# Expert tiles in groups of two with short lags, and routing scores from the residual sum

**Trace summary.** The page is one execution under the profiler, slowest core; times in us unless marked ns, Lnnn a source line. Parts: engine busy times, 40 slices in busy tenths (PEclk is TensorE's granted clock), DMA queues, the critical chain, the costliest instruction groups (busy, mean ns, idle before and its releaser), DMA issues.

```text
span 225.6 us, 4528 instructions
## 1 busy us (share of the span) xinstructions
PE 187.6 (83%) x1068; PEld 157.1 (70%) x1068; DVE 154.2 (68%) x647; ACT 125.2 (56%) x353; POOL 102.2 (45%) x133
## 2 busy tenths in 40 slices
PE   6589999999998999999999589986986699993000
PEld 2467888888896888899898589775865478882000
DVE  0457666688889889789887885999885527776000
ACT  2016657457673775865786444455643447887200
POOL 6001331222354324765717143436677635777760
PEclk9999999999999999999999957999697969999555
DMA  4961449500630501613301172115666675732210
GB/s 123 353 224 48 142 129 349 174 0 3 247 128 3 186 0 46 242 55 97 135 1 51 54 199 84 51 49 168 180 195 249 190 214 147 220 122 74 87 42 0
DMA packets 21225, 28.56 MB, mean 127 GB/s; under 512 B 3117, under 2 KB 16942, under 8 KB 21072
## 3 DMA queue, kind: packets, MB, share of 16 engines
q1 hardware_dynamic: 17168, 19.34, 27.3%
q0 software_dynamic: 3456, 8.66, 10.5%
q10 hardware_dynamic: 576, 0.26, 0.6%
HBM read 18.52 MB, written 10.65 MB: 129 GB/s over the span
## 4 chain that ended last, share of the span: by engine, by line
PE 59%; DVE 11%; issue 8%; DMA 6%; SPq 5%; POOL 4%; ACT 3%; DVEq 1%; POOLq 1%; ACTq 0%
PE bank L990 20%; PE bank L1006 13%; PE pair_banks L1040 6%; POOL out L504 4%; PE bank L1117 4%; PE bank L1065 4%; DMA xT_sb<-in_xT 3%; PE bank L1030 3%; PE bank L1050 3%; PE pair_banks L1117 2%; PE bank L1017 2%; SPq L415 2%; DVE ctxn L717 2%; DMA xs<-routed_rows 1%; SPq L416 1%
## 5 line engine op out<-in xcount | busy, mean ns | idle before, releaser
L990 PE MATMUL bank<-wkq,xTs 128*128 128x512 f32 (+1 forms) x198 | 52.3, 400 | 2.5 <-DVE wkq L643 1.5
L504 POOL DMA_INDIRECT out<-o_sb,xs_id x39 | 37.9, 972 | 22.6 <-ACT o_sb L599 15.2
L495 POOL DMA_INDIRECT routed_rows<-x,row_of x32 | 32.6, 1020 | 20.7 <-DVE row_of L779 12.6
L488 POOL TENSOR_TENSOR esum<-esum,ekn 128x256 f32<-128x256 f32 x24 | 20.1, 837 | 48.2 <-ACT ekn L539 48.2
L1117 PE MATMUL bank<-w_sb,xsT 128*128 x128 | 37.2, 418 | 4.7 <-DVE yc L868 2.7
L990 PEld LDWEIGHTS bank<-wkq,xTs 128*128 128x128 f32 x198 | 34.1, 189 | 8.8 <-DVE wkq L643 1.9
L567 ACT ACTIVATE ek<-neg_s,neg_max 128x256 f32<-128x256 f32 x32 | 16.3, 509 | 41.5 <-DVE neg_max L679 41.5
L1006 PE MATMUL bank<-ekn,x_sb 128*128 128x256 f32 x128 | 32.6, 380 | 0.5 <-ACT ekn L539 0.3
L1117 PEld LDWEIGHTS bank<-w_sb,xsT 128*128 128x128 f32 x128 | 23.9, 208 | 8.9 <-issue 6.7
L1006 PEld LDWEIGHTS bank<-ekn,x_sb 128*128 128x128 f32 x128 | 23.8, 189 | 5.4 <-issue 1.2
L1040 PE MATMUL pair_banks<-kvd,eT_sb 128*128 128x136 f32 x128 | 21.6, 294 | 3.7 <-DVE ctxn L717 2.8
(11 more groups left out here) (124 smaller groups left out, 318.9 us busy)
## 6 DMA issues: line engine op xcount, KB each, us to landing
xs<-routed_rows SPq DMA_DIRECT2D x39, 132.0 KB, 2.3
xT_sb<-in_xT SPq DMA_DIRECT2D x8, 512.0 KB, 4.5
x_sb<-in_x SPq DMA_DIRECT2D x8, 512.0 KB, 5.0
w_sb<-in_W SPq DMA_DIRECT2D x2, 1024.0 KB, 9.1
routed_rows<-filler SPq DMA_DIRECT2D x8, 132.0 KB
bias_sb<-in_b SPq DMA_DIRECT2D x1, 1024.0 KB, 7.1
out<-o_sb,xs_id POOLq DMA_INDIRECT x39, 2.5
routed_rows<-x,row_of POOLq DMA_INDIRECT x32, 2.6
```

What stands on the lines that cost most here:

```text
L488: pool.tensor_tensor(esum[:, b % 2, :], first_in, ekn[:, t % E_RING, :], ALU.add).then_inc(esum_ready, 1)
L495: pool.indirect_dma_start(out=rows, out_offset=bass.IndirectOffsetOnAxis(ap=row_of[:, t:t + 1], axis=0), in_=x1[:, t, :], in_offset=None, ...
L504: pool.indirect_dma_start(out=out, out_offset=bass.IndirectOffsetOnAxis(ap=xs_id[:, n:n + 1], axis=0), in_=o_sb[:, n % Y_RING, :], in_offs ...
L990: last = pe.matmul(proj_ps[t % 2][:, part, :], xTs[:, t % XT_RING, xi, c, :], wkq[:, wi, c, part, :], start=(xi + wi + c == 0), stop=((xi, ...
```

**Timings so far.**

- median of 3 runs: 227.49 us (225.86 to 230.69)
- profiled execution: 227.29 us, span 225.6 us
- PE busy: 187.6 us (83%)
- VectorE (DVE) busy: 154.2 us (68%)
- ScalarE (ACT) busy: 125.2 us (56%)
- GpSimd (POOL) busy: 102.2 us (45%)
- granted TensorE clock, mean: 0.926

**Reference program.**

```python
def attn(x):                      # x: [4, 1024, 256]
    q = softmax((x @ Wq.T + bq) @ Wfq.T + bfq)
    k = softmax((x @ Wk.T + bk) @ Wfk.T + bfk)
    v = x @ Wv.T + bv
    scores = einsum('bhsd,bhtd->bhst', split(q), split(k))
    return merge((scores / scores.sum(-1)) @ split(v))

def ffn(x):
    idx = argmax(einsum('bsd,td->bst', x, sign(tile_sigs)), -1)
    return (einsum('bsd,tde->bste', x, W) + b)[..., idx, :]   # the chosen expert's row

x = layernorm(x + attn(x))
return layernorm(x + ffn(x))
```

**Change tried.**

- Expert tiles start at step 68 in place of 72. The first 12 go through the later stages in groups of two in place of four, and each stage follows the one before it by fewer steps.
- The scores take the residual sum y in place of the normalised x1. For this the signs are centred once at the start (each expert's mean sign is taken off), so that a row's mean drops out; its positive scale doesn't alter the argmax. Transposes, copy and scores of a pair stand at 6, 7 and 8 steps after its own in place of 9, 10 and 11. The copy stands first in its step on ScalarE.
- Everything that follows the scores (route, ranks, place, counts, tables, scatter of x1) stands three steps earlier.

```diff
-EARLY_SLOT = 72
+EARLY_SLOT = 68
...
+EXPERT_GROUPS = [2] * (PACED // 2) + [4] * 6 + [3]
+EXPERT_GROUP_FIRST = [sum(EXPERT_GROUPS[:g]) for g in range(len(EXPERT_GROUPS))]
+def group_index(n):
+    return max(g for g in range(len(EXPERT_GROUPS)) if EXPERT_GROUP_FIRST[g] <= n)
...
-    _slot = c_slot(group_of(_n)[-1]) + 6 + (_n % GROUP) * (2 if _n < PACED - GROUP else 1)
-    NORM_SLOTS.append(max([_slot] + [other + 1 for other in NORM_SLOTS[-1:]]))
+def save_slot(n):
+    return c_slot(n) + (0 if n < PACED else 1)
+def product_slot(n):
+    return c_slot(n) + (1 if n < PACED else 2)
+def bias_slot(n):
+    return product_slot(n) + 1
+def stats_slot(n):
+    return product_slot(n) + (1 if n < PACED else 2)
+def deviation_slot(n):
+    return stats_slot(group_of(n)[-1]) + 1
 def norm_slot(n):
-    return NORM_SLOTS[n]
+    return deviation_slot(n) + 1 + n - group_of(n)[0]
...
-            return group_slot(g) + 15 + t - GROUP_FIRST[g]
+            return group_slot(g) + 12 + t - GROUP_FIRST[g]
...
             for S in range(SLOTS):
+                for p in pairs.get(S - 7, ()):
+                    save_yT(p)
                 for p in pairs.get(S - 7, ()):
                     deviations(p)
...
-                for p in pairs.get(S - 10, ()):
-                    save_x1T(p)
...
-                for n in tiles_c.get(S - 1, ()):
+                for n in saves_c.get(S, ()):
                     save_xsT(n)
-                for n in tiles_c.get(S - 5, ()):
+                for n in deviations_c.get(S, ()):
...
+            def centre_signs():
+                dve.wait_ge(sign_summed, 1)
+                dve.scalar_tensor_tensor(out=centred[:, :, :], in0=count_ps[:, None, :].to_broadcast([P, 2, X]),
+                                         scalar=-1.0 / E, in1=sign[:, :, :], op0=ALU.mult,
+                                         op1=ALU.add).then_inc(sign_ready, 1)
...
-                for g in groups.get(S - 12, ()):
+                for g in groups.get(S - 9, ()):
                     routing = route(g)
-                for g in groups.get(S - 14, ()):
+                for g in groups.get(S - 11, ()):
                     routing = place(g)
-                if S - 16 in cut_at:
-                    table = tables(cut_at[S - 16])
+                if S - 13 in cut_at:
+                    table = tables(cut_at[S - 13])
...
             def token_transposes(p):
-                pe.wait_ge(x1_ready, 2 * p + 2)
+                pe.wait_ge(y_ready, p + 1)
...
-                        last = pe.transpose(x1T_ps[:, t, c, :], x1[:, 2 * p + t, c * P:(c + 1) * P], ident[:, :])
+                        last = pe.transpose(yT_ps[:, t, c, :], y[:, (2 * p + t) % Y_RING, c * P:(c + 1) * P],
+                                            ident[:, :])
...
-                        last = pe.matmul(score_ps[:, 2 * p + t - GROUP_FIRST[g], :], x1T[:, p % 2, t, c, :],
-                                         sign[:, c, :], start=(c == 0), stop=(c == 1))
+                        last = pe.matmul(score_ps[:, 2 * p + t - GROUP_FIRST[g], :], yT[:, p % 2, t, c, :],
+                                         centred[:, c, :], start=(c == 0), stop=(c == 1))
...
+            def sum_signs():
+                pe.wait_ge(sign_whole, 1)
+                for c in range(2):
+                    last = pe.matmul(count_ps, ones[:, :], sign_half[:, c, :], start=(c == 0), stop=(c == 1))
+                last.then_inc(sign_summed, 1)
...
-                for p in pairs.get(S - 9, ()):
+                for p in pairs.get(S - 6, ()):
                     token_transposes(p)
-                for p in pairs.get(S - 11, ()):
+                for p in pairs.get(S - 8, ()):
                     scores(p)
...
-                for g in groups.get(S - 13, ()):
+                for g in groups.get(S - 10, ()):
                     ranks(g)
-                if S - 15 in cut_at:
-                    counts(cut_at[S - 15])
+                if S - 12 in cut_at:
+                    counts(cut_at[S - 12])
...
-                for n in tiles_c.get(S - 2, ()):
+                for n in products_c.get(S, ()):
```

More of the change, by code:

```diff
@@ L74, in c_slot @@
     return EARLY_SLOT + 2 * n if n < PACED else EARLY_SLOT + 2 * PACED + n - PACED
+EXPERT_GROUPS = [2] * (PACED // 2) + [4] * 6 + [3]
+EXPERT_GROUP_FIRST = [sum(EXPERT_GROUPS[:g]) for g in range(len(EXPERT_GROUPS))]
+def group_index(n):
+    return max(g for g in range(len(EXPERT_GROUPS)) if EXPERT_GROUP_FIRST[g] <= n)
 def group_of(n):
-    return range(n - n % GROUP, min(n - n % GROUP + GROUP, EXPERT_TILES))
+    g = group_index(n)
+    return range(EXPERT_GROUP_FIRST[g], EXPERT_GROUP_FIRST[g] + EXPERT_GROUPS[g])
 def ends_group(n):
@@ L86, in group_cols @@
     return slice(group_of(n)[0], group_of(n)[-1] + 1)
-NORM_SLOTS = []
-for _n in range(EXPERT_TILES):
-    _slot = c_slot(group_of(_n)[-1]) + 6 + (_n % GROUP) * (2 if _n < PACED - GROUP else 1)
-    NORM_SLOTS.append(max([_slot] + [other + 1 for other in NORM_SLOTS[-1:]]))
+def save_slot(n):
[8 more added lines that the diff above has]
+    return stats_slot(group_of(n)[-1]) + 1
 def norm_slot(n):
-    return NORM_SLOTS[n]
+    return deviation_slot(n) + 1 + n - group_of(n)[0]
 def at(slot_of, count, lag=0):
@@ L164, in build @@
         sign = sb("sign", [P, 2, X])
+        sign_half = sb("sign_half", [P, 2, X], F16)
+        centred = sb("centred", [P, 2, X])
         iota_i = sb("iota_i", [P, 2 * X], I32)
@@ L196, in build @@
         x1 = sb("x1", [P, NT, ROW])
-        x1T = sb("x1T", [P, 2, 2, 2, P])
+        yT = sb("yT", [P, 2, 2, 2, P])
         best = sb("best", [P, GROUP_MOST])
@@ L249, in build @@
         ctx_pair = pair_banks[:, :, 0:2 * KVW].rearrange("p t (h e) -> p t h e", h=2)
-        x1T_ps = bank[5][:, :].rearrange("p (t c n) -> p t c n", t=2, c=2)
+        yT_ps = bank[5][:, :].rearrange("p (t c n) -> p t c n", t=2, c=2)
         score_ps = bank[6][:, 0:GROUP_MOST * X].rearrange("p (t e) -> p t e", t=GROUP_MOST)
@@ L262, in xsT_bank @@
         def xsT_bank(n):
-            return (2, 7)[n % 2] if n < PHASE_FIRST[-1] else (2, 7, 4)[n % 3]
+            if n < PHASE_FIRST[-1]:
+                return 2 if n < 1 else (2, 7)[n % 2]
+            return (2, 7, 4)[n % 3]
         def last_in_bank(bank_of, n):
@@ L279, in build @@
         ones_ready, consts, consts_v = sem("ones_ready"), sem("consts"), sem("consts_v")
-        sign_step, sign_ready, prep, w_ready = sem("sign_step"), sem("sign_ready"), sem("prep"), sem("w_ready")
+        sign_step, sign_whole, sign_summed, sign_ready = sem("sign_step"), sem("sign_whole"), sem("sign_summed"), sem("sign_ready")
+        prep, w_ready = sem("prep"), sem("w_ready")
         b_widened, fold_ready, fold_high, fold_saved = sem("b_widened"), sem("fold_ready"), sem("fold_high"), sem("fold_saved")
@@ L291, in build @@
         rstd_ready, nmr_ready, x1_ready = sem("rstd_ready"), sem("nmr_ready"), sem("x1_ready")
-        x1T_ready, x1T_saved, scored = sem("x1T_ready"), sem("x1T_saved"), sem("scored")
+        yT_ready, yT_saved, scored = sem("yT_ready"), sem("yT_saved"), sem("scored")
         best_ready, is_best_ready, ranked_best = sem("best_ready"), sem("is_best_ready"), sem("ranked_best")
@@ L355, in build @@
         gs, kvs = at(g_slot, NT), at(kv_slot, BATCHES)
-        tiles_c, norms_c = at(c_slot, EXPERT_TILES), at(norm_slot, EXPERT_TILES)
+        tiles_c, saves_c = at(c_slot, EXPERT_TILES), at(save_slot, EXPERT_TILES)
+        products_c, biases_c = at(product_slot, EXPERT_TILES), at(bias_slot, EXPERT_TILES)
+        stats_c, norms_c = at(stats_slot, EXPERT_TILES), at(norm_slot, EXPERT_TILES)
+        deviations_c = at(deviation_slot, EXPERT_TILES)
         cut_at = {group_slot(g): k for k, g in enumerate(CUT_GROUP)}
@@ L426, in _ @@
                     if n >= XS_RING and n % GROUP == 0:
-                        sp.wait_ge(xs_id_saved, n // GROUP - XS_RING // GROUP + 1)
+                        sp.wait_ge(xs_id_saved, group_index(n - XS_RING + GROUP - 1) + 1)
                     sp.dma_start(xs[:, n % XS_RING, :], rows[bass.ds(start[n % GROUP], P), :]
@@ L500, in scatter_out @@
             def scatter_out(n):
-                pool.wait_ge(xs_id_saved, n // GROUP + 1)
+                pool.wait_ge(xs_id_saved, group_index(n) + 1)
                 pool.wait_ge(f_normed, n + 1)
@@ L546, in deviations, with save_yT @@
                 act.activation(rstd[:, pair_of(p)], lnv[:, pair_of(p)], ACT.Exp, scale=-0.5).then_inc(rstd_ready, 1)
-            def save_x1T(p):
-                act.wait_ge(x1T_ready, p + 1)
+            def save_yT(p):
+                act.wait_ge(yT_ready, p + 1)
                 if p >= 2:
                     act.wait_ge(scored, p - 1)
-                act.copy(x1T[:, p % 2], x1T_ps).then_inc(x1T_saved, 1)
+                act.copy(yT[:, p % 2], yT_ps).then_inc(yT_saved, 1)
             def save_gT(b):
@@ L588, in expert_deviations @@
                 cols = group_cols(n)
```

(48 more changed lines are left out.)

**Estimate beforehand.** The last 19 expert tiles' load, then GpSimd's scatters (about 24 us, about 6 after), bound the end. Routing 4.5 us earlier and fewer queued scatters, against two more tiles, net about 5 us: 222.5 us, 218.5 to 226.5.

**Outcome.** Slower: a run takes 2.3% more time than it did.

The kernel became slower: 233.33 us (231.25 to 236.69, four runs) beside 227.45 us, a ratio of 1.0226 with a 95% interval of 1.0162 to 1.0290; whether it is slower by more than 2% the interval leaves open. The profiled execution took 233.44 us, its span is 231.7 us, 6.1 more than before.

The account below looks back on a forecast made before the run.

Parts of the forecast that it names:

- the end follows that load: Last phase: GpSimd's 19 scatters, 1.27 us apart, set the pace; the end shifts as its first tile's load does, about 5 us.
- ScalarE's and the sign sums' extra work off the path: Smaller expert groups' extra ACT work and the sign sums at the start: off the path, no time counted.
- About two more expert tiles, partly in idle time: Among the attention tiles: about two more expert tiles, nearly 1 us of VectorE each, partly in idle time, against the gain.
- Three steps earlier, 1.5 us a step, so 4.5 us: Routing, from scores on the residual sum: three steps earlier at 1.5 us a step, 4.5 us gained.
- What holds the load is a queue: Before the last load: group five's fourth tile, scattered at 161.84, lands at 164.7; only then loads and eight pad stores go on.
- The way to the other side: Attention steps, 130 to 155: short lags make ScalarE and TensorE wait, stretching beyond the three steps saved; 229 us; slower 0.07.

Follow-up runs that it names:

- experts part alone: Changed kernel with scores back to x1 in the steps of before and expert tiles from step 72, groups of two, short lags; 233.88 us, ratio to before 1.0107.
- scores part alone: Changed kernel with expert tiles back to step 72, groups of four and the lags of before; 232.25 us, ratio to before 1.0128.

**Why the prediction was wrong.**

The kernel was forecast at 222.5 us, faster by the 5 us by which the load of the last 19 expert tiles was to come earlier; it took 233.3 us, and that load came 6.1 us later (188.4 us beside 181.7, with 0.6 us of later start in it).

- **What was right: the end follows that load.** From the landing of the last phase's first tile to the end of the span it took 43.9 us before and 43.3 after; GpSimd's 19 last scatters kept their 1.28 us.
- **The main cause was a step that the prediction didn't cost at all: what moving the scores does to the front.** It called ScalarE's and the sign sums' extra work off the path and took everything up to the first expert tiles as unchanged. From the first to the 11th residual sum (the front) the changed kernel took 78.3 us, the kernel before 73.5; that is 4.8 of the 6.1 us. With the scores part of the change alone it was 78.3 as well, with the experts part alone 73.2, so the loss belongs to the move of the scores. TensorE runs its steps in order and was the busy engine there (72.6 of 73.5 us before). Of the 4.8 us, 2.3 are idle time that it gained and 2.6 busy time (both rounded up). It now transposes the residual sum one step behind the add that makes it and waited for that add, 3.0 us at its weight loads (1.5 in the two traces with the same front and without the collision told below), where before the transposes waited for nothing. The busy time is the transposes and scores of one more pair that fall into the front (1.8) and the contexts' matmuls, which are slower behind scores or rank products than behind projections (0.8). The early work is spared again behind the front, the waiting isn't: counted from the first residual sum to that load, TensorE was busy 120.0 us before and 120.3 in the changed kernel, and idle 11.7 and 17.4.
- **What parts of the 4.8 us are shown.** 1.6 us came from a collision: GpSimd's add on the expert weights (64.11) got ahead of VectorE's residual sum (64.24), which then took 2.88 us in place of 0.69. In two other kernels with the same front the residual sum went first, and the front took 76.7. Which add goes first is luck of the execution: of the six profiled kernels with moved scores three had the collision; in the kernel before, the two adds were 1.4 us apart. With the scores part alone and one step later the waits at the transposes were gone and the front took 74.9, but of these 1.8 us TensorE's busy time has 1.6, so that the step between add and transposes saved no more than 0.2 us of idle time in all; most of the 1.8 is the other order and place of TensorE's work. The 1.5 us that remained are half busy time, half idle time in other places. The place of the copy of the transposed sum within ScalarE's step isn't a cause: moved back, the front took 78.4 us.
- **The collision.** The Trainium skill, "SBUF — State Buffer", section "Who interferes with whom", says that a VectorE instruction with two inputs in SBUF contends with a GpSimd instruction that reads SBUF, and that the order of issue decides which of the two is blocked. The traces agree: 2.88 us for the add when GpSimd was first, 0.68 when VectorE went first, and then 2.94 us for GpSimd's in place of 2.46.
- **"About two more expert tiles, partly in idle time" was mis-sized.** Three more went through VectorE between the 11th and the 16th residual sum (8 in place of 5), and that stretch took 33.6 us beside 30.3; among kernels with the scores in the steps of the change it grew from 29.4 to 33.6 with 5 to 8 tiles, 1.4 us for each, not 1 us less some idle time. With the tiles started at step 72 again and the short lags kept it was 30.8. The end waits for the last routing group and not for those tiles; what their early start did save was a wait for their buffers, 16.6 us from the row numbers to the load in place of 18.7 with the start at 72.
- **"Three steps earlier, 1.5 us a step, so 4.5 us" treated steps as having a fixed length.** From the last residual sum to the last group's row numbers it took 9.2 us in place of 11.0, 1.8 us less; 3.4 us less with the scores part alone. A step is as long as the slowest engine makes it, and the steps that were left had the expert tiles in them.
- **"What holds the load is a queue", the fourth scatter of group five,** was true of the kernel before only. That scatter did come 7 us earlier (154.75 beside 161.84), and the sync queue then stood for other things. Its waits in the changed kernel, 140 to 190 (us in total, times, longest):

```profile
SPq L440 <- DVE row_tab L878: 24.0, 2, 19.3
SPq L461 <- ACT xs_id L617: 2.7, 1, 2.7
...
SPq L448 <- DVE pad_tab L842: 1.0, 1, 1.0
```

  First it waited for the buffers that the expert tiles still held (L461), then for the counts that the pads need (L448). Those came late on VectorE, whose timeline shows it standing 2.2 us for an expert product of TensorE ahead of them:

```profile
171.72 0.18 DVE L822 TENSOR_REDUCE row_of<-at_row 128x4 int32<-128x32 f32 x1
174.10 0.42 DVE L911 TENSOR_TENSOR yc<-bank,bias_sb 128x256 f32<-128x256 f32 x1 [2.20 <-PE bank L1169]
...
175.12 0.13 DVE L842 CAST pad_tab<-bank 128x8 int32<-128x8 f32 x1
```

- **The way to the other side** that the prediction named, steps stretched by short lags between 130 and 155, ending at 229 us, had the kind of failure right and the place and the reason wrong: the larger stretch lies ahead of 130, from the scores part, and the later one went by the number of expert tiles and not by their lags (30.8 us with short lags and 6 tiles, 32.1 with longer ones and 7).

What stays open: the totals of the variants, ratios of 1.0107 to 1.0317, have intervals 0.015 to 0.044 wide that overlap for nearly all pairs of them (the experts part alone and the change with expert tiles from step 72 are clear of each other), so the causes rest on the stretches of the traces, one profiled execution for each kernel, and not on the totals. The ends of matmuls are modelled in the traces, so the split of the front into busy and idle time is good to some tenths of a microsecond. How much of the 1.8 us gained behind the last residual sum is the work that moved into the front wasn't measured.

**What to carry to other kernels.**

Where every engine runs numbered steps in order, moving work to an earlier step doesn't buy the steps' length: look at what the engine that is busiest there will stand for in the new place, and at which of its instructions come to stand behind which others. A step more between producer and consumer ended the waits at that place here, but not the loss: the kernel with the scores part alone took 232.3 us without it and 231.9 with it. Work that the end doesn't wait for, put among work that it does wait for, can cost more than its own time there. When the last wait of a queue is removed, cost the next ones in it before booking the gain.

**What the runs showed of the hardware that was not expected.**

Two microseconds of the tail go by TensorE's granted clock just after the last load, when it had been waiting for that load. Stretch, length, busy times of PE, PEld, DVE, ACT and POOL, granted clock, DMA share and GB/s, for the changed kernel and then for the one with the scores part alone:

```profile
188.40:193.00 4.60, 4.59 (x24) 3.81 (x25) 2.20 (x7) 3.08 (x8) 1.94 (x2) 1.00 0.61 175
```

```profile
187.70:192.00 4.30, 4.23 (x12) 3.37 (x13) 0.76 (x2) 1.74 (x4) 0.97 (x1) 0.50 0.59 154
```

At 1.00, the level of 2.4 GHz, TensorE did 24 matmuls there, at 0.50, the level of 1.2 GHz, 12. From the load to the start of the last output scatter it took 36.2 us at 1.00 (the change, and the change with expert copy and products a step later), 36.7 and 37.6 where the first 4.3 us had a mean of 0.60 (before, and the experts part alone) and 38.2 to 38.8 at 0.50 (the other four). The tiles of that stage and their lags are the same in all of them.

Whether an instruction of 0.7 us takes 2.9 can hang on a tenth of a microsecond: the two adds began 0.13 us apart in one execution and 0.01 us in another, with 2.2 us between the outcomes for VectorE.
